# Linear experts: five gate banks instead of two, the last 512 tokens in two halves, and small weights of three stages loaded one stage ahead

**Trace summary.** How to read it: one execution, slowest core, us unless ns; L and a number is a source line. 1 busy time by engine, 2 the same in 40 slices (tenths; PEclk the granted TensorE clock), 3 DMA queues, 4 the chain that set the end, 5 groups by cost and what they waited for, 6 DMA issues and landing times.

```text
span 1130.6 us, 12200 instructions; the slowest of 8 cores (1123.3 to 1130.6 us)
## 1 busy us (share of the span) xinstructions
PE 994.3 (88%) x3826; PEld 405.6 (36%) x3826; DVE 692.2 (61%) x1203; ACT 516.7 (46%) x894; POOL 265.3 (23%) x413
## 2 busy tenths in 40 slices
PE   7877887897998999999995799999998567999995
PEld 4322222553443444344452222222222232344432
DVE  7669999683344344343435778777784365777623
ACT  5466666422334333433344356666566341244551
POOL 0046676400000000000000723323322011543421
PEclk9998999998999999999997869999999877999997
DMA  4308000006975676576316055000000246400000
GB/s 114 77 7 273 1 1 0 1 1 133 271 168 112 149 154 144 125 157 155 85 25 154 23 117 122 6 6 6 7 6 6 75 123 187 182 1 6 6 6 17
DMA packets 28929, 90.61 MB, mean 80 GB/s; under 512 B 9817, under 2 KB 12698, under 8 KB 21586
## 3 DMA queue, kind: packets, MB, share of 16 engines
q1 hardware_dynamic: 26824, 88.87, 32.2%
q10 hardware_dynamic: 504, 0.80, 0.3%
q0 software_dynamic: 1536, 0.16, 0.1%
HBM read 84.26 MB, written 3.82 MB: 78 GB/s over the span
## 4 chain that ended last, share of the span: by engine, by line
PE 62%; DVE 13%; ACT 8%; issue 7%; DMA 4%; POOL 3%; SPq 2%; POOLq 0%; ACTq 0%; DVEq 0%
PE f_acc L1284 12%; PE f_pg L1314 12%; PE a_acc L2562 7%; PE a_ring L1814 6%; PE a_ring L2528 6%; PE a_score L2545 5%; PE a_e_acc L1830 4%; DVE ms_hs L797 3%; ACT ms_decay L741 2%; DVE a_mx L2635 2%; PE l_prod L1070 1%; ACT ms_c_sb L746 1%; ACT a_prob L2590 1%; DMA e_qst<-scratch2q 1%; SPq L2445 1%
## 5 line engine op out<-in xcount | busy, mean ns | idle before, releaser
L2590 ACT ACTIVATE a_prob<-a_score 128x512 f32<-128x512 f32 (+3 forms) x384 | 183.6, 548 | 115.9 <-PE a_score L2545 76.8
L2635 DVE TENSOR_REDUCE a_mx<-a_ring 128x1 f32<-128x512 f32 x288 | 186.6, 683 | 41.4 <-PE a_ring L2528 39.9
L1364 ACT ACTIVATE f_sg<-f_pg 128x512 f32<-128x512 f32 x162 | 96.4, 597 | 173.2 <-PE f_pg L1314 173.2
L1425 DVE TENSOR_TENSOR f_hid<-f_slot,f_sg 128x512 f32<-128x512 f32 x120 | 83.1, 693 | 121.5 <-ACT f_sg L1364 121.5
L2528 PE MATMUL a_ring<-e_kst,e_qst 72*128 72x512 bf16 x352 | 134.1, 396 | 17.4 <-DMA e_qst<-scratch3q 6.3
L2545 PE MATMUL a_score<-e_qst,e_kst 75*128 75x512 bf16 (+3 forms) x384 | 133.9, 364 | 6.7 <-ACT a_prob L2590 4.9
L1314 PE MATMUL f_pg<-xn,early 128*128 128x512 f32 x216 | 114.3, 612 | 8.6 <-ACT f_sg L1364 6.0
L1284 PE MATMUL f_acc<-f_hid,early 128*128 128x512 f32 x216 | 113.1, 606 | 5.0 <-DVE f_hid L1425 5.0
L2002 POOL MEMSET vst<- 128x2048 f32 x2 | 3.6, 1805 | 395.8 <-DVEq L81 395.8
L2562 PE MATMUL a_acc<-a_prob,vst 128*32 128x512 f32 (+3 forms) x768 | 93.8, 561 | 0.1
L774 POOL TENSOR_TENSOR ms_hc<-ms_hs,ms_c_sb 128x1024 f32<-128x1024 f32 x31 | 73.1, 2358 | 33.0 <-DVE ms_hs L797 33.0
(11 more groups left out here) (362 smaller groups left out, 1460.0 us busy)
## 6 DMA issues: line engine op xcount, KB each, us to landing
f_slot<-table SPq DMA_DIRECT2D x60, 512.0 KB, 6.5
r_slot<-table SPq DMA_DIRECT2D x20, 512.0 KB, 6.6
e_w<-in_e_w SPq DMA_DIRECT2D x10, 768.0 KB, 10.3
early<-in_e_w SPq DMA_DIRECT2D x6, 1152.0 KB, 19.3
wide<-table SPq DMA_DIRECT2D x48, 128.0 KB, 5.6
f_late<-in_e_w SPq DMA_DIRECT2D x3, 1152.0 KB, 21.3
wide<-table SPq DMA_DIRECT2D x8, 256.0 KB, 4.8
e_qst<-scratch2q SPq DMA_DIRECT2D x9, 192.0 KB
```

The costliest lines, as they stand in the source:

```text
L1364: act.activation(sg[:, k % BUF, :], pg[:, k % 2, :], ACT.Silu).then_inc(sg_ready, 1)
L1425: dve.tensor_tensor(hid[:, k % BUF, :], experts.slot(n)[:, r % QUAD, :], sg[:, k % BUF, :], ALU.mult).then_inc(hid_ready, 1)
L2590: act.activation(prob[:, g % 2, hh, lows[g]:CH], score[:, n % NSC, 0:CH - lows[g]], ACT.Exp, scale=scale).then_inc(prob_ready, 1)
L2635: dve.tensor_reduce(mx[:, hh, qt, half:half + 1], slot[:, 0:k1 - k0], AX.X, ALU.max).then_inc(ring.emptied, 1)
```

**Old kernel.**

| what | before |
|---|---|
| time, median of 3 | 1134.58 us |
| profiled execution: its time, span of its slowest core | 1132.42 us, 1130.6 us |
| spans of the 8 cores | 1123.3 to 1130.6 us |
| TensorE busy over the span | 994.3 us (88%) |
| VectorE, ScalarE, GpSimd busy | 692.2, 516.7, 265.3 us |
| chain of waits, TensorE's share; its two largest lines | 62%; down L1284 12%, gate L1314 12% |
| ScalarE's Silu on `pg`, 512 tokens, L1364 | 597 ns each |
| VectorE's product into `hid`, L1425 | 693 ns each |
| loads into a slot, L1216 | 80 of 512.0 KB |

**Reference program.**

```python
xn = layernorm(x)
s = L0_attn(xn); g = silu(L0_ffn(xn)); x = x + s * g      # selective scan; 16 experts
xn = layernorm(x)
# layer 1: linear attention, then
out = out @ Wo
gate = sigmoid(x @ G1 @ G2)
out = out * gate
out = (out - mean(out)) / sqrt(var(out) + EPS) * gamma + beta
# its experts: 160 of 64 hidden channels, top 8 per token, and a shared one
h1 = silu(einsum('th,eih->eti', x, w_gate))
h1w = h1 * combine.T[:, :, None]
routed = einsum('eti,ehi->th', h1w, w_down)
shared = silu(x @ w_gate_shared.T) @ w_down_shared.T
x = x + s * silu(routed + shared)
# layer 2: plain softmax attention, 16 experts; layer 3: rotary attention, causal, 8 experts
```

**Modification.** The small weights get classes of their own, whose tiles and semaphore live outside the stage that uses them; their loads are issued in the stage before. In the scan (`ms`) one wait moves.

```diff
@@ the scan
                 make_drive(0)
-                dve.wait_ge(loaded, 32)
                 for m in range(M - 1):
                     scan(m, 0)
                     make_drive(m + 1)
                     if m == FIRST_SUM:
+                        dve.wait_ge(loaded, 32)
                         dve.wait_ge(y_mm, NS)
@@ linear_attention
             def _(sp):
+                finish.sync_load(sp)
                 router.sync_store(sp, 0)
@@
+class FinishWeights:
+    def __init__(self, io, sb, sem):
+        self.wo, self.g1, self.g2 = sb("wo", [P, P]), sb("g1", [P, HD]), sb("g2", [HD, P])
+        self.gamma, self.beta = sb("gamma", [P, 1]), sb("beta", [P, 1])
+        ...
+    def sync_load(self, sp):
+        load(sp, self.loaded, self.loads)
@@ finish_linear
-    LAG = 2
-    BUF = 3
+    LAG, GATES = 5, 5
+    BUF = 4
+    HALF = CH // 2
...
-        pg, acc, stat = ps("pg", [P, 2, CH]), ps("acc", [P, NC, CH]), ps("stat", [P, CH])
+        pg, acc, stat = ps("pg", [P, GATES, CH]), ps("acc", [P, NC, CH]), ps("stat", [P, CH])
...
-            order[NB + 7 + 4 * i] = (len(side) + i, *e)
-        tail = [(len(order) + i, *e) for i, e in enumerate((("next mean", 1), ("next var", 1)))]
+            order[NB + LAG + 6 + 5 * i] = (len(side) + i, *e)
         SUM = {NB + LAG - 1: 0}
-        NEXT = {NB + 15: 0}
+        NEXT = {NB + LAG + 15: 0}
+        BEHIND = 3
+        pieces = [slice((NC - 1) * CH + i * HALF, (NC - 1) * CH + (i + 1) * HALF) for i in range(2)]
+        mean_of, var_of = [pg[:, i, 0:HALF] for i in range(2)], [pg[:, 2 + i, 0:HALF] for i in range(2)]
@@ sync engine
-                load(sp, loaded, [(wo[:, :], io["o1_w"]), (g1[:, :], io["a1_g1"]), (g2[:, :], io["a1_g2"]),
-                                  (gamma[:, :], io["a1_gamma"]), (beta[:, :], io["a1_beta"])])
@@ TensorE
-                    if k >= 2:
-                        pe.wait_ge(sg_ready, k - 1)
-                    pe.matmul(pg[:, k % 2, :], weight(r, 0), cut(xn, c), start=True, stop=True).then_inc(gate_mm, 1)
+                    if k >= GATES:
+                        pe.wait_ge(sg_ready, k - GATES + 1)
+                    pe.matmul(pg[:, k % GATES, :], weight(r, 0), cut(xn, c), start=True, stop=True).then_inc(gate_mm, 1)
...
-                for e in tail:
-                    keep_clock(pe, pg[:, 0, :], average, CLOCK_STEPS)
-                    beside(*e)
-                keep_clock(pe, pg[:, 0, :], average, CLOCK_TAIL)
+                keep_clock(pe, pg[:, GATES - 1, :], average, CLOCK_STEPS)
+                for i, at_piece in enumerate(pieces):
+                    pe.wait_ge(last_x, i + 1)
+                    pe.matmul(mean_of[i], average[:, :], x[:, at_piece], start=True, stop=True).then_inc(last_mean, 1)
+                for i, at_piece in enumerate(pieces):
+                    pe.wait_ge(last_sq, i + 1)
+                    pe.matmul(var_of[i], average[:, :], sq[:, at_piece], start=True, stop=True).then_inc(last_var, 1)
+                keep_clock(pe, pg[:, GATES - 1, :], average, CLOCK_TAIL)
@@ ScalarE, behind the last step
-                sums(NC - 1)
-                for e in tail:
-                    beside(*e)
-                root([NC - 1], 1)
+                act.wait_ge(down_mm, NC * NB)
+                for i, at_piece in enumerate(pieces):
+                    act.activation(fs[:, at_piece], acc[:, NC - 1, i * HALF:(i + 1) * HALF], ACT.Silu).then_inc(last_fs, 1)
+                act.activation(table[:, :], epst[:, :], ACT.Ln).then_inc(table_in, 1)
+                ...  # Square of dev, Ln of var_of[i] with eps, Exp of -0.5 x, each in two halves
@@ VectorE
-                dve.wait_ge(loaded, 80)
                 for k in range(N):
...
-                    if k == NORM + 1:
+                    if k == NORM + BEHIND:
                         for c in range(NC):
                             norm(c)
...
-                    if k - 1 in NEXT:
-                        next_norm(NEXT[k - 1])
-                add_sum(NC - 1)
-                for e in tail:
-                    beside(*e)
-                next_norm(NC - 1)
+                    if k - BEHIND in NEXT:
+                        next_norm(NEXT[k - BEHIND])
+                ...  # fs * s, x + fs, x - mean_of[i], dev * rs, each in two halves
@@
+class OutWeights:
+    ...  # w and bias of an attention's output, loaded in attend, behind side.load
@@ finish_attention
-                load(sp, loaded, [(w[:, :], io[f"o{tag}_w"]), (bias[:, :], io[f"o{tag}_b"])])
...
-                pe.wait_ge(loaded, 32)
+                out_weights.wait(pe)
...
-                dve.wait_ge(loaded, 32)
+                out_weights.wait(dve)
```

More of the change, by code:

```diff
@@ L961, in wait_stored, with linear_attention @@
         eng.wait_ge(self.stored[c], 16 * len(self.rows))
-def linear_attention(nc, io, xn, s, angles, router, linear, experts):
+def linear_attention(nc, io, xn, s, angles, router, linear, experts, finish):
     G = 2
@@ L1172, in _, with wait @@
                     pass
+class FinishWeights:
+    def __init__(self, io, sb, sem):
+        self.wo, self.g1, self.g2 = sb("wo", [P, P]), sb("g1", [P, HD]), sb("g2", [HD, P])
+        self.gamma, self.beta = sb("gamma", [P, 1]), sb("beta", [P, 1])
+        self.loaded = sem("finish_in")
+        self.loads = [(self.wo[:, :], io["o1_w"]), (self.g1[:, :], io["a1_g1"]), (self.g2[:, :], io["a1_g2"]),
+                      (self.gamma[:, :], io["a1_gamma"]), (self.beta[:, :], io["a1_beta"])]
+    def sync_load(self, sp):
+        load(sp, self.loaded, self.loads)
+    def wait(self, eng):
+        eng.wait_ge(self.loaded, 16 * len(self.loads))
 class WideExperts:
@@ L1220, in wait_slot, with finish_linear @@
         eng.wait_ge(self.slot_in[n % self.SLOTS], 32 * (n // self.SLOTS + 1))
-def finish_linear(nc, io, xn, s, x, average, router, experts, prefetch):
+def finish_linear(nc, io, xn, s, x, average, router, experts, finish, prefetch):
     NB, QUAD, N = experts.BLOCKS, experts.QUAD, experts.BLOCKS * NC
-    LAG = 2
-    BUF = 3
+    LAG, GATES = 5, 5
+    BUF = 4
+    HALF = CH // 2
     with stage(nc, "f1") as (sb, ps, sem):
-        wo, g1, g2 = sb("wo", [P, P]), sb("g1", [P, HD]), sb("g2", [HD, P])
-        gamma, beta, epst = sb("gamma", [P, 1]), sb("beta", [P, 1]), sb("eps", [P, 1])
+        wo, g1, g2, gamma, beta = finish.wo, finish.g1, finish.g2, finish.gamma, finish.beta
+        epst, table = sb("eps", [P, 1]), sb("table", [P, 1])
         late = sb("late", [P, NB - experts.EARLY, 2, P])
@@ L1235, in finish_linear @@
         sg, hid = sb("sg", [P, BUF, CH]), sb("hid", [P, BUF, CH])
-        low, gate = sb("low", [HD, T]), sb("gate", [P, T])
+        gate = sb("gate", [P, T])
         dev, sq, rs, fs = (sb(n, [P, T]) for n in ("dev", "sq", "rs", "fs"))
-        pg, acc, stat = ps("pg", [P, 2, CH]), ps("acc", [P, NC, CH]), ps("stat", [P, CH])
-        loaded, eps_set = sem("loaded"), sem("eps_set")
+        low = fs[0:HD, :]
+        pg, acc, stat = ps("pg", [P, GATES, CH]), ps("acc", [P, NC, CH]), ps("stat", [P, CH])
+        eps_set = sem("eps_set")
         gate_mm, down_mm = sem("gate_mm"), sem("down_mm")
@@ L1245, in finish_linear @@
         scaled, gated, x_ready, xn_ready = sem("scaled"), sem("gated"), sem("x_ready"), sem("xn_ready")
+        last_fs, last_gated, last_x, last_mean, last_dev, last_sq, last_var, last_log, last_rs = (
+            sem(f"last_{n}") for n in ("fs", "gated", "x", "mean", "dev", "sq", "var", "log", "rs"))
+        table_in = sem("table_in")
         def cut(t, c):
@@ L1288, in beside @@
                     if i == 0:
-                        pe.wait_ge(loaded, 80)
+                        finish.wait(pe)
                     else:
@@ L1355, in _ @@
                 stat_of = {}
-                for i, what, c in [*order.values(), *tail]:
+                for i, what, c in order.values():
                     if what in ("var", "next var"):
@@ L1363, in _ @@
                         act.wait_ge(hid_ready, k - BUF + 1)
-                    act.activation(sg[:, k % BUF, :], pg[:, k % 2, :], ACT.Silu).then_inc(sg_ready, 1)
+                    act.activation(sg[:, k % BUF, :], pg[:, k % GATES, :], ACT.Silu).then_inc(sg_ready, 1)
                     if k in order:
@@ L1372, in _ @@
                         root([NEXT[k]], 1)
-                sums(NC - 1)
-                for e in tail:
-                    beside(*e)
-                root([NC - 1], 1)
+                act.wait_ge(down_mm, NC * NB)
+                for i, at_piece in enumerate(pieces):
+                    act.activation(fs[:, at_piece], acc[:, NC - 1, i * HALF:(i + 1) * HALF], ACT.Silu).then_inc(last_fs, 1)
+                act.activation(table[:, :], epst[:, :], ACT.Ln).then_inc(table_in, 1)
+                for i, at_piece in enumerate(pieces):
+                    act.wait_ge(last_dev, i + 1)
+                    act.activation(sq[:, at_piece], dev[:, at_piece], ACT.Square).then_inc(last_sq, 1)
```

(67 more changed lines are left out.)

**Forecast.** TensorE was taken as the bound of the linear-expert stage (336 products x 0.86 = 289 us). Gains of 17 + 3 + 1.4 + 0.3, about 22 us, led to a forecast of 1112.5 us, between 1108 and 1120.

**Outcome.** The kernel now needs 1.7% less time.

The changed kernel takes 1117.44 us (median of 4 runs, 1111.81 to 1127.74) where the kernel before took 1135.38 us in the same comparison. The ratio is 0.9829, with a 95% interval of 0.9804 to 0.9855: 16 to 22 us faster. The profiled execution took 1111.81 us with a span of 1110.0 us (before: 1130.6 us). The forecast was 1112.5 us, between 1108 and 1120.

A forecast was written before the change was run, and what follows sets the result against it.

The forecast's parts named there:

- where ScalarE changes tables: Linear-expert stage: five steps of lead, 8.6 us, would cover TensorE's gap of 7.1 us near 342 us, recurring near 460.
- The forecast's term for this stage: Linear-expert stage, first gate to last down: 20 of 308.9 us are lost, and the change gains 17.
- the start of the stage was held by the small loads: Linear-expert stage: VectorE's first product waits 8.8 us for small loads; loaded earlier, with five gate banks, TensorE runs on.
- some slots: Linear-expert stage: 1 to 2 us of the loss were left for late slots.
- the end of the stage: Linear-expert stage, last down product to xn: 10.1 us becomes 7, a gain of 3.
- Nothing later refills these gains: Whole kernel: the gains of 17, 3, 1.4 and 0.3 us are not lost again in later stages.
- the wait for its weights: Scan's first step: it waits 1.48 us for the weights at its end only; gain 1.4 us.
- The 0.3 us from the plain attention's output weights: After the plain attention: VectorE's two reciprocals still hold the last piece, so the gain is only 0.3 us.
- The forecast's four terms: Gains of 17 (expert stage), 3 (its end), 1.4 (scan) and 0.3 us (after plain attention), about 22 us.

**Why the forecast held, and which of its terms did not.**

**The main cause** is that TensorE no longer runs out of work in the linear-expert stage. From its first gate product to its last down record the stage went from 306.9 to 291.6 us (means of 8 cores), 15.3 of the 19.8 us by which the mean span shrank. Before, TensorE idled 9.6 to 11.4 us in it on each core, 10.7 on the mean: 3.4 and 2.3 us where ScalarE changes tables, on every core, and the rest in the first 10 us. In the changed kernel seven cores idle not at all. The rest of the gain, some 5 us by difference, is products that ran at a lower clock before: from 330 to 360 us the granted clock was 0.94 on every core, and it is now 1.00. With the lead alone put back to two steps and two banks the stage took 303.5 us, and the idle stretches at the table changes came back exactly, 3.4 and 2.3 us, with a lower granted clock behind both on two of the four cores looked at, and behind the second alone on the other two. With three steps it took 294.5 us and kept 1.8 and 0.6 us idle. A lead counts by its time: 7.0 us lie between two Silus at the first table change and about 5.9 at the second, and less two steps of 1.72 us (3.6 and 2.5) or three (1.9 and 0.7) that is nearly the idle time measured. Five steps are 8.6 us and leave none; at the first table change the down product that came closest to waiting still had its operand 1.8 us ahead (core 4). The fourth buffer of `sg` and `hid` was there in both of these kernels and didn't help by itself; whether five steps would do with three buffers wasn't tried.

The first gap is three table loads with four activations between them, the second three with two. The Trainium skill, "ScalarE: Activation LUTs", section *What ACT_TABLE_LOAD costs*, gives 1283 ns for the load; every load in these traces takes 1.28 us, so they agree. The same section adds a drain of about 1380 ns to each switch, 2.66 us in all; here the load starts 0.02 us behind one activation and the next activation at most 0.02 us behind the load (332.29, 332.31 and 333.61 us with three steps of lead), so a switch costs about 1.3 us in this case, and the measurement decides.

**The forecast's term for this stage**, 17 us with 1 to 2 us left for late slots, was nearly right. On the seven cores with no late slot the stage takes 291.1 us, 15.8 less than before; the eighth lost 3.9 us. The forecast took its 308.9 us, to the end of the last down product, from the slowest core, and the slowest core of the changed kernel has 291.7 us, which is 17.2 less; measured as the means are, that core had 308.3 us before and the mean 306.9. So what is off in this term is mostly the choice of the core.

**That the start of the stage was held by the small loads** was right. With these loads put back at its start it took 295.8 us, 4.7 more than 291.1. What came in their place was slot 0, for which VectorE waits until 5.5 us behind the first gate; TensorE doesn't notice, since the down product of step 0 comes only behind the sixth gate. The two causes overlap: undone one at a time they cost 12.4 and 4.7 us, together 17.1, where the stage gained 15.8.

**That some slots** (loads of routing weights) **would be late** was right, and the queue's order is why: the fifth slot stood behind 3.4 MB of late weights, with the DMA engines full. With these weights and the next stage's small ones moved behind the seventh slot all cores took 291.1 us, and the slowest landing fell from 26.9 to 17.4 us. The Trainium skill, "DMA: Bandwidth & Descriptors", section *Queues, rings and completion order*, says that each DMA engine consumes a ring's descriptors in the ring's order; the drop of 9.5 us when 3.4 MB went behind agrees.

**A step that failed is the end of the stage**, forecast at 7 us from the last down product to xn, 3 us less. It gained 1.9: from the last down record to the next stage 10.92 us became 9.01. The chain through xn came to 7.65 us from the last down product's end, 0.65 over the forecast, and the forecast followed only that chain. It didn't ask when TensorE would be through with the dummy products that keep its clock. Those became the last to end, and with six of sixteen left out the stage was 0.57 us shorter.

**"Nothing later refills these gains" failed as well.** With the wait for its weights moved the scan starts 1.1 us earlier (forecast 1.4), but the linear attention behind it takes 1.0 us longer. Most of it, 0.8 us on the mean of the cores, is the store of the routing table: on core 0 the load of slot 0, which waits for it, is issued 2.1 us after the second store before, and 3.0 us after it in the changed kernel. These are the sync engine's lines of core 0's timeline, before:

```profile
261.08 0.59 SPq L958 DMA_DIRECT2D table<-r_low  x1
263.16 1.13 SPq L1216 DMA_DIRECT2D r_slot<-table  x2
```

and after:

```profile
260.39 0.60 SPq L958 DMA_DIRECT2D table<-r_low  x1
263.37 1.13 SPq L1234 DMA_DIRECT2D r_slot<-table  x2
```

Why the store takes longer stays open. The five loads at that stage's head aren't the reason: with them moved away the stage was still at 58.3 us. Another placement of the tiles is a candidate that wasn't tried. The output stage and the rotary attention together took 0.9 us more as well, 0.2 of it in the output stage; why is open.

**The 0.3 us from the plain attention's output weights** did not come: its output stage took 15.6 us before and 15.8 after. VectorE's reciprocals still end 3.9 us into it, as forecast, but the product of the mean over the first 512 tokens, which follows, now takes 2.1 us on all 8 cores. Before, it took 1.1 us on five cores, whose stage was 15.3 to 15.5 us long, and 2.1 on three, with 15.9 to 16.0. So the early loads win 0.2 us where this product is equally slow, and the slower product takes that back on the others. With the loads put back, five cores had 1.1 us again. The chain of core 4 of the changed kernel:

```profile
876.97 2.09 PE o_mean L2788 x2
```

**The plain attention gained 3.7 us that nobody forecast**, and the only code of the change in it, the two loads of the output weights, doesn't explain it: with them taken out again it still took 302.9 us on the mean of 8 cores, against 304.8 before. Its length goes with the granted clock from 60 to 80 us into it. Core 4 before, which takes 307.5 us:

```profile
643.70:663.70 20.00, 19.92 (x60) 5.11 (x60) 12.55 (x23) 9.55 (x16) 3.80 (x13) 0.50 0.76 147
```

Core 6 after, which takes 299.4 us:

```profile
626.80:646.80 20.00, 19.65 (x81) 5.46 (x79) 15.50 (x29) 11.70 (x21) 4.55 (x18) 0.76 0.80 147
```

Over these two executions and that of the kernel with three steps of lead, a core with 0.50 there takes 306.0 to 307.5 us (one 303.4), with 0.57 to 0.62 it takes 301.8 to 303.2, with 0.66 to 0.76 299.0 to 300.3. Before, four of the eight cores were at 0.50, after one. With three steps of lead, and the same code as after in this stage, two were. Why the clock differs stays open, and it isn't shown to be chance. The changed kernel, the one with the late weights moved and the one with three steps, all with the same code in this stage, have means of 301.1, 301.5 and 301.8 us over 8 cores against 304.8. In seven other executions of the kernel before, the cores with a mean granted clock of 0.94 or more have mean spans of 1128.0 to 1130.4 us, not below the 1127.3 of the profiled one, against 1107.5 to 1110.7 for such cores in four executions of the changed kernel. So a gain of some 20 us of the mean core recurs.

**The total came out near the forecast partly by luck.** The forecast's four terms add up to about 22 us; these four measured 18.1 (15.3 for the expert stage, 1.9 for its end, 1.1 for the scan, and a loss of 0.2 behind the plain attention). The linear attention, the stretch ahead of it and the later stages took back 2.1 that the forecast didn't count, and the plain attention gave 3.7 that it didn't count either. Without the last the mean core would have gained 16 us and not 19.8. The time is that of the slowest of eight cores: single late cores (1117.9 us for one core of a run whose others took 1106.5 to 1112.5) help to make the median 1117.4 us where the profiled run had 1111.8. That last step is argued from the runs' core times and not isolated.

**What to carry to other kernels.**

Measure a lead in microseconds of the fed engine's work and hold it against the feeder's longest gap, table loads included; a lead that is too short costs the uncovered part, and more where the clock falls behind the pause. That banks beyond the gap are only insurance is argued and not measured, as no run had four. When a stage's last chain is shortened, list what every other engine still does up to the border, dummy work above all. What is queued ahead of a refill delays it (3.4 MB ahead of the fifth slot were worth 9.5 us of its slowest landing), so bulk that is needed late goes behind the refills that are needed soon.

**What was not expected of the hardware.**

The length of a pause alone doesn't say what becomes of TensorE's clock. With three steps of lead, pauses of 1.8 and 0.6 us left the granted clock at 1.00 on all 8 cores, but the pause of 1.9 us for the late slot was followed by 0.69, and one of 3.4 us by pairs of records of 1.71 us on one core and of 0.86 us on another of the same execution. With the late weights moved, all 8 cores ran 291 us of float32 products back to back, at a granted clock of 1.00 behind the start. The same store of 64 KB behind one of 256 KB let the next load go 2.1 to 2.3 us after it in the kernel before and 2.6 to 3.1 us after it in the changed kernel and all five that were made from it, on every core but one (3.95 us), and nothing in these runs says why.
